# Four small steps of an attention round placed anew: copies of maxima and sums, the division's product, and the save of the sums

**Profile.** One profiled execution on the slowest core, in us unless ns is written; L12 is line 12 of the kernel. 1 busy time (PEld: TensorE's weight loads), 2 busy tenths in 40 slices (PEclk: granted clock), 3 DMA queues, 4 the chain that ended last, 5 costly groups with the idle time before them and its releaser, 6 DMA issues. The chain is left out here.

```text
span 820.6 us, 18188 instructions
## 1 busy us (share of the span) xinstructions
PE 757.2 (92%) x7116; PEld 252.7 (31%) x7116; DVE 720.8 (88%) x882; ACT 646.7 (79%) x1189; POOL 151.2 (18%) x222
## 2 busy tenths in 40 slices
PE   5646979999999999999999999999999999998996
PEld 3422532222222222222222222222222223345554
DVE  2457789999999999999999999999999999477556
ACT  2503259999999999999999999999999998874442
POOL 5311225363500000000000000000000001143444
PEclk9857659999999999999999999999999999999998
DMA  5331340202000000000000000000000000000001
GB/s 174 105 114 28 115 117 33 74 21 75 23 22 22 28 25 27 28 22 22 22 23 22 21 24 25 27 26 27 23 22 23 23 2 3 2 2 0 28 27 51
DMA packets 16893, 30.68 MB, mean 37 GB/s; under 512 B 4456, under 2 KB 12520, under 8 KB 16104
## 3 DMA queue, kind: packets, MB, share of 16 engines
q1 hardware_dynamic: 15688, 23.24, 8.6%
q10 hardware_dynamic: 1120, 6.29, 2.3%
HBM read 22.97 MB, written 5.77 MB: 35 GB/s over the span
## 5 line engine op out<-in xcount | busy, mean ns | idle before, releaser
L704 DVE TENSOR_REDUCE mx<-ps 128x1 f32<-128x1024 f32 x512 | 586.8, 1216 | 16.6 <-PE ps L1034 16.0
L581 ACT ACTIVATE prob<-ps 128x512 f32<-128x512 f32 x1024 | 556.4, 597 | 47.6 <-PE ps L1068 34.8
L1082 PE MATMUL ps<-prob,vop 128*32 128x256 f32 x4096 | 327.7, 392 | 9.9 <-ACT acc_sb L570 9.9
L1034 PE MATMUL ps<-kop,qop 48*128 48x512 f16 x1024 | 305.2, 392 | 13.6 <-DMA kop<-k_pieces 12.2
L1068 PE MATMUL ps<-qop,kop 51*128 51x512 bf16 x1024 | 310.5, 386 | 1.6 <-DVE attn L731 0.8
L1082 PEld LDWEIGHTS ps<-prob,vop 128*32 128x32 f32 x4096 | 81.1, 108 | 216.9 <-issue 108.5
L1068 PEld LDWEIGHTS ps<-qop,kop 51*128 51x128 f16 x1024 | 60.5, 94 | 214.0 <-ACT prob L581 180.6
L403 POOL TENSOR_TENSOR mpc<-mx,zeros 128x16 bf16<-128x16 f32 x32 | 7.1, 223 | 498.8 <-DVE mx L704 498.8
L1196 PE MATMUL ps<-qop,upT 128*128 128x512 f16 x256 | 59.5, 380 | 5.5 <-DVE rest L837 5.4
L1034 PEld LDWEIGHTS ps<-kop,qop 48*128 48x128 bf16 x1024 | 53.3, 94 | 25.4 <-issue 20.2
L442 POOL TENSOR_TENSOR prob<-rest,prob 128x512 f16<-128x512 f32 x24 | 28.1, 1180 | 35.4 <-ACT prob L553 35.4
(11 more groups left out here) (111 smaller groups left out, 431.7 us busy)
## 6 DMA issues: line engine op xcount, KB each, us to landing
qop<-q_pieces SPq DMA_DIRECT2D x64, 192.0 KB
q_pieces<-pcs SPq DMA_DIRECT2D x16, 192.0 KB, 3.3
fraw<-in_L_ffn_W_up ACTq DMA_DIRECT2D x2, 1024.0 KB, 8.0
xr<-in_L_attn_x SPq DMA_DIRECT2D x4, 512.0 KB, 7.5
fraw<-in_L_ffn_W_gate ACTq DMA_DIRECT2D x2, 1024.0 KB, 4.9
fraw<-in_L_ffn_W_down ACTq DMA_DIRECT2D x2, 1024.0 KB, 7.1
kop<-k_pieces SPq DMA_DIRECT2D x8, 192.0 KB
out<-kop SPq DMA_DIRECT2D x3, 512.0 KB, 3.0
```

The lines of the kernel that those rows point to most:

```text
L581: nc.scalar.activation(prob[:, t % PSLOTS, :], ps[:, 4 + slot_of(t) % 3, :], ACT.Exp, scale=SCALE).then_inc(prob_done, 1)
L704: v.tensor_reduce(mx[:, c % 2, p:p + 1], ps[:, 2 * (p % 2):2 * (p % 2) + 2, :], AX.XY, ALU.max, negate=True).then_inc(max_done, 1)
L1034: last = pe.matmul(ps[:, 2 * (p % 2) + half, :], qop[rows, c, j, P * st:P * (st + 1)], kop[rows, b, HG * hg + j, :], start=True, stop=True)
L1082: last = pe.matmul(ps[VW * j:VW * (j + 1), ACC, cols], vop[:, b, key_tile(t), HG * hg + j, :], prob[:, t % PSLOTS, cols], start=(group == ...
```

**Old kernel.**

- time, median of 3 runs: 821.62 us (819.97 to 822.25)
- profiled execution: 822.44 us, span 820.6 us
- busy over the span: TensorE 757.2, VectorE 720.8, ScalarE 646.7, GpSimd 151.2 us
- 200 to 400 us: TensorE 196.71, VectorE 199.52, ScalarE 188.45, GpSimd 24.47 us busy; granted clock 1.00
- one round in the trace: VectorE's 16 reductions start at 409.58 us, the next ones at 428.39 us: 18.81 us apart
- inside it: TensorE's transposes of the saved sums start at 426.45 us, that of the maxima at 426.91 us

**Computes.**

```python
q, k, v = x @ Wq.T, x @ Wk.T, x @ Wv.T              # x: (2, 1024, 256); 4 queries x 8 heads of 8
scores = einsum('bsqhd,bthd->bqhst', qh, kh) / sqrt(8)
a_dot  = einsum('bqhst,bthd->bsqhd', softmax(scores), vh)
sigma_q = elu(q)
a_mem  = sigma_q @ memory / (sigma_q @ memory_norm)
x = layernorm(x + a_dot * (1 - w) + a_mem * w)       # w = sigmoid(memory_weight)
x = layernorm(x + (silu(x @ wu.T) * (x @ wg.T)) @ wd.T)   # wu, wg, wd ternary, 1024 wide
```

**Change tried.** VectorE's copy of the transposed maxima (`copy_mt`) is now done by ScalarE. ScalarE also copies the transposed sums from PSUM to a new SBUF tile (`copy_sums`); both come behind the exponential of t = 19, and TensorE's score t = 22 waits for these copies. VectorE takes the reciprocal from SBUF (`invert`), and GpSimd multiplies (`normalize`). The save of the finished sums stands behind the exponential of t = 6, where it stood behind t = 7. The last round is divided by VectorE alone, as before.

```diff
-        rden = sb("rden", [P, TPC, HG])
+        rden = sb("rden", [P, 2, TPC, HG])
+        sums = sb("sums", [P, 2, TPC, HG, DH + 1])
...
@@ GpSimd
+            def normalize(i, c):
+                q = 4 * i + c
+                pool.wait_ge(rden_done, q + 1)
+                pool.tensor_tensor(attn[:, i, c // 2, :, HG * DH * (c % 2):HG * DH * (c % 2 + 1)].rearrange("p t (h d) -> p t h d", h=HG),
+                                   sums[:, c % 2, :, :, 0:DH], rden[:, c % 2, :, :].unsqueeze(3).broadcast_to([P, TPC, HG, DH]),
+                                   ALU.mult).then_inc(sel_used, 1)
...
             def quad(i, c):
                 if exists(i, c, 1):
                     split_max(*at(i, c, 1))
+                if not is_first(i, c):
+                    normalize(*at(i, c, -1))
...
@@ ScalarE
+            def copy_mt(i, c, bank=MISC):
+                q = 4 * i + c
+                act.wait_ge(mt_ready, q + 1)
+                if q >= 2:
+                    act.wait_ge(mrow_in[(c - 2) % 4], 32 * ((q - 2) // 4 + 1))
+                nc.scalar.activation(mrow[:, c % 2, :], ps[0:PIECES * PAIRS, bank, 0:P // 2].bitcast(BF16), ACT.Copy).then_inc(mt_copied, 1)
...
+            def copy_sums(i, c):
+                q = 4 * i + c
+                act.wait_ge(sel_ready, q + 1)
+                if q >= 2:
+                    act.wait_ge(sel_used, q - 1)
+                sel = ps[:, MISC, SEL0:SEL0 + TPC * SELW].rearrange("p (t h w) -> p t h w", t=TPC, w=VW // 2)[:, :, 0:2 * HG - 1:2, :]
+                nc.scalar.activation(sums[:, c % 2, :, :, :], sel[:, :, :, 0:DH + 1], ACT.Copy).then_inc(sel_copied, 1)
...
                     nc.scalar.activation(prob[:, t % PSLOTS, :], ps[:, 4 + slot_of(t) % 3, :], ACT.Exp,
                                          scale=SCALE).then_inc(prob_done, 1)
-                    if t == 2 * HG - 1 and not first:
+                    if t == MISC_SLOT - 1:
+                        if exists(i, c, 1):
+                            copy_mt(*at(i, c, 1))
+                        if not first:
+                            copy_sums(*at(i, c, -1))
+                    if t == 2 * HG - 2 and not first:
                         save_acc(*at(i, c, -1))
...
@@ VectorE
-            def copy_mt(i, c, bank=MISC):
...
-                v.tensor_copy(mrow[:, c % 2, :], ps[0:PIECES * PAIRS, bank, 0:P // 2].bitcast(BF16)).then_inc(mt_copied, 1)
-
-            def normalize(i, c):
+            def invert(i, c):
+                q = 4 * i + c
+                dve.wait_ge(sel_copied, q + 1)
+                if q >= 2:
+                    dve.wait_ge(sel_used, q - 1)
+                v.reciprocal(rden[:, c % 2, :, :], sums[:, c % 2, :, :, DH]).then_inc(rden_done, 1)
...
-                if exists(i, c, 1):
-                    copy_mt(*at(i, c, 1))
                 if not is_first(i, c):
-                    normalize(*at(i, c, -1))
+                    invert(*at(i, c, -1))
...
@@ TensorE, misc_read: waited for by the score t = 22
-                    pe.wait_ge(sel_used, 4 * i + c)
+                    pe.wait_ge(sel_copied, 4 * i + c)
```

More of the change, by code:

```diff
@@ L214, in attention_ffn_kernel @@
         score_b, prob_done, pv_done = sem("score_b"), sem("prob_done"), sem("pv_done")
-        acc_saved, sel_ready, rden_done, sel_used = sem("acc_saved"), sem("sel_ready"), sem("rden_done"), sem("sel_used")
+        acc_saved, sel_ready, sel_copied = sem("acc_saved"), sem("sel_ready"), sem("sel_copied")
+        rden_done, sel_used = sem("rden_done"), sem("sel_used")
         f_in, fsum_done, fsum_all, fscale_step = sem("f_in"), sem("fsum_done"), sem("fsum_all"), sem("fscale_step")
@@ L536, in _ @@
                     copy_x(ch + 1)
+                if ch == 2:
+                    copy_mt(0, 0, 2)
             act.dma_start(fraw_to(0), f_dram[0]).then_inc(f_in2, 16)
@@ L709, in early_max, with normalize_last @@
                 take_max(0, k // PAIRS, [k % PAIRS])
-            def copy_mt(i, c, bank=MISC):
+            def invert(i, c):
                 q = 4 * i + c
[L714 to L721, removed]
-                v.tensor_copy(mrow[:, c % 2, :], ps[0:PIECES * PAIRS, bank, 0:P // 2].bitcast(BF16)).then_inc(mt_copied, 1)
-            def normalize(i, c):
+                dve.wait_ge(sel_copied, q + 1)
+                if q >= 2:
+                    dve.wait_ge(sel_used, q - 1)
+                v.reciprocal(rden[:, c % 2, :, :], sums[:, c % 2, :, :, DH]).then_inc(rden_done, 1)
+            def normalize_last(i, c):
                 q = 4 * i + c
@@ L728, in normalize @@
                 dve.wait_ge(sel_ready, q + 1)
-                v.reciprocal(rden[:, :, :], sel[:, :, :, DH]).then_inc(rden_done, 1)
+                dve.wait_ge(sel_used, q)
+                v.reciprocal(rden[:, c % 2, :, :], sel[:, :, :, DH]).then_inc(rden_done, 1)
                 dve.wait_ge(rden_done, q + 1)
                 v.tensor_tensor(attn[:, i, c // 2, :, HG * DH * (c % 2):HG * DH * (c % 2 + 1)].rearrange("p t (h d) -> p t h d", h=HG),
-                                sel[:, :, :, 0:DH], rden[:, :, :].unsqueeze(3).broadcast_to([P, TPC, HG, DH]),
+                                sel[:, :, :, 0:DH], rden[:, c % 2, :, :].unsqueeze(3).broadcast_to([P, TPC, HG, DH]),
                                 ALU.mult).then_inc(sel_used, 1)
@@ L888, in _ @@
             early_max(17)
-            copy_mt(0, 0, 2)
             early_max(18)
@@ L920, in _ @@
             make_hidden(7)
-            normalize(ITERS - 1, 3)
+            normalize_last(ITERS - 1, 3)
             for g in range(1, CHUNKS):
```

**Outcome.** The kernel now needs 0.67% more time.

The changed kernel takes 826.34 us (median of 6 runs, 825.27 to 827.25), the kernel before 821.02 us (818.66 to 822.25): ratio 1.0067, 95% interval 1.0052 to 1.0082. The profiled execution took 826.64 us, its span is 824.8 us.

What follows compares the result with a forecast made beforehand. It took VectorE, TensorE and ScalarE to bound the 18.81 us attention round together. Later transposes, less VectorE wait in exchange, made +0.12 us a round, over 32 rounds +4 us: 825.5 us, range 814 to 832 us.

Steps and rivals of the forecast that it cites:

- +0.12 us in each of 32 rounds: Attention rounds: transposes, burst and next exponential about 0.2 us later, less wait for VectorE in exchange; +4 us in all.
- 292 ns less on VectorE: Attention rounds: the change takes the 292 ns product off VectorE, along with a 206 ns copy.
- The save moved forward makes the rounds longer: Save behind the seventh exponential instead of the eighth: delays the exponentials after it, so each round takes 0.12 us more.
- 0.2 us later: TensorE's transposes wait for the eighteenth exponential, put at 426.63 us; they began at 426.45, so come about 0.2 us later.
- 543 ns per exponential: ScalarE's pace in the attention rounds, 460.0 us / 847, with 12 exponentials running without a break after the copy of the sums.
- The gain of the earlier save: Save starts near 420.07 us instead of 420.23, freeing TensorE's next burst only some 0.16 us earlier.
- All three engines must be relieved: Attention rounds: VectorE hardly idles, TensorE and ScalarE turn at the same rate, so a gain needs relief of all three.
- the 0.2 us forecast: VectorE in each round: some 0.2 us freed, since its reciprocal then waits for ScalarE's copy, ending near 427.9 us.
- The copies on ScalarE are nearly free: Two small copies behind the twentieth exponential, where ScalarE idles 0.64 us before 428.06: nearly free.
- an estimated 0.4 us: Time of ScalarE's two small copies in a round, estimated from the 206 ns copy.

**Why the prediction came near, and what it missed.**

The prediction was slower, 825.5 us, as +0.12 us in each of 32 rounds; measured were 826.34 us, 5.3 us above the kernel before. The direction came out, and the size in part by luck: in the traces the rounds, where all of the time was forecast, hold 2.2 us of it, less than forecast, and 4.1 us come from a place that the prediction never looked at.

- **The main cause was not in it.** The largest part in the traces, 4.1 us, lies behind the rounds: from the first operation of the hidden layer to the end the kernel takes 114.23 us instead of 110.09. In the last round GpSimd's product for the division, put ahead of the low halves of the hidden tiles, waits 24.2 us for a reciprocal that can start only at 719.2 us, behind TensorE's transposes of the sums and ScalarE's copy of them, while the halves could start from about 711 us; VectorE then waits for their buffers. With the product behind the first five of those halves in that round alone, the stretch took 110.12 us and the kernel 823.87 us (ratio 1.0028 instead of 1.0067). With the save put back as well the same move is worth 3.7 us in the traces; 0.45 us of the 4.1 go with a fall of TensorE's granted clock near 740 us that only the changed kernel's profile has. In the timed runs the move is worth 3.2 and 3.5 us and the moved save 2.5 to 3.4 us, each uncertain by nearly 2 us, so there the two costs can't be ranked. The prediction called the product 292 ns less on VectorE and did not ask what stands behind it in GpSimd's program in the last round. The Trainium skill, "TensorE: Matmul & The Clock Gate", in its table of specifications, gives GpSimd a strict first-in-first-out queue; the trace agrees: no low half started ahead of the waiting product.
- **The save moved forward makes the rounds longer: right in kind.** With the save put back into the changed kernel, 29 rounds took 545.64 us instead of 548.20; with the save alone moved in the kernel before, 548.55 instead of 546.03, and the kernel 825.11 us (ratio 1.0041). By VectorE's runs of reductions a round takes 18.90 us instead of 18.81: 0.09 us more, not 0.12.
- **Where it costs was wrong.** The prediction let ScalarE's chain of exponentials hold back the transposes, to 0.2 us later, on the strength of 543 ns per exponential. That figure held waits for TensorE, although the timeline shows those exponentials as one run without a break: in it they start 0.50 and 0.62 us apart by turns (422.38, 423.00, 423.49, 424.11 us), two in each of TensorE's steps of 1.11 us. Behind the moved save, where ScalarE has work waiting, they start 0.48 us apart (420.41, 420.88, 421.36, 421.84, 422.31 us), and from the sixth on ScalarE keeps TensorE's pace again. The transposes do come later, by 0.11 us (7.18 us behind the start of the last products of the previous round instead of 7.07), and that is what the steps before them have lost and gained. The time is lost earlier: the score t = 11 needs the bank of t = 8, whose exponential now stands one save later, and TensorE waits 0.19 us there, while its stall at the save shrinks only from 0.40 to 0.32 us. The gain of the earlier save was put at 0.16 us and was 0.08: the prediction let it start 0.05 us behind the end of those last products as the trace shows it, and it started 0.14 us behind it (419.77 to 419.91 us).
- **"All three engines must be relieved": right for VectorE, wrong for ScalarE.** With the save put back and the product behind the halves, VectorE idled 0.26 us a round, about the 0.2 us forecast, and the round stayed at 18.81 us: the kernel took 821.44 us, ratio 0.9993 (0.9979 to 1.0006). TensorE's timeline adds up to the same 18.81 us: 16 steps of 1.112, 0.40 more at the save and 0.62 more at the transposes. That these steps and stalls hold the round is argued from this sum; no run shortened one of them. ScalarE was not at its limit: 32 exponentials at 0.48 us and the save at 0.5 make about 16 us of the 18.81, an estimate from the starts above.
- **The copies on ScalarE are nearly free: right.** They fill time in which it waited for TensorE; 29 rounds are no longer with them than without, in either place of the save (545.64 and 546.03 us, 548.20 and 548.55 us). They took 261 and 277 ns, and end one behind the other within 0.44 us (427.16 to 427.60), where an estimated 0.4 us was taken. That ScalarE had to make a copy of the sums for GpSimd at all fits the Trainium skill, "GPSIMD Engine Reference", section 1, by which GpSimd has no access to PSUM; no run here shows that by itself.
- **A small gain went unseen.** In the round before the last, VectorE does the work of a normalization ahead of its copies, and TensorE waited 0.83 us there for VectorE's product (to 693.67 us). With the copies on ScalarE the stretch from the last full rounds to the hidden layer takes 33.42 us instead of 33.94, and TensorE no longer has that wait.

In the traces: rounds +2.2, the stretch behind them -0.5, tail +4.1, and a start that was 1.6 us earlier and varies by more between executions. These sum to the +4.2 us between the two spans. The timed runs give 5.3 us; the 1.1 us between them lie within what the start varies, and no run shows where they come from.

**What to carry to other kernels.**

An operation that is moved to an engine with time to spare takes its wait along: look up, for each round that differs from the rest, the last one above all, what stands behind it in that engine's program, and when its input comes. An engine without idle time is not yet the limit when another has a round of the same length; add up the steps and stalls of the others before paying for its relief. Nor is a run of instructions without a gap a sign of an engine at its limit: compare their starts with those of the engine that feeds it. And an earlier start of one step on a shared engine delays what it overtakes: follow the bank or buffer that the overtaken operation frees to the next instruction that needs it.

**What the runs showed of the hardware.**

Four 128x256 f32 scalings by VectorE took 1.38 us with GpSimd idle beside them, and 3.06 us beside GpSimd's subtractions of 128x512 tiles (723.18 to 726.24 beside 723.12 to 725.44 us); with the product later in the last round they took 1.37 us. One by one, the first two took 1.24 and 1.25 us, and each ended 0.15 us behind the end of a subtraction; the last two, with none beside them, took 0.40 us each, and the subtractions kept their 1.15 to 1.20 us. VectorE's 128x512 operations of the hidden layer, which read PSUM, took 0.69 us beside a subtraction as without one. Part of the tail's loss, 1.7 us, is this: late work on GpSimd fell onto work of VectorE that it had not met before. The Trainium skill, "GPSIMD Engine Reference", section 1, says that the two share their SBUF interfaces, with contention when VectorE runs in a two-port mode or has two SBUF inputs; the trace agrees that the scalings slow down, and does not show which of the two cases it is.

Exponentials of 128x512 out of PSUM followed one another every 0.48 us where ScalarE was not kept waiting (five in a row from 420.41 us, behind the moved save), though each is shown as 0.59 to 0.65 us long.
